# Expert phase: token list by small matmuls, buffers in the output's memory, last shared slice behind the tiles

### Which function is being tuned?

```python
gu_s = x2 @ shared_w_gate_up.T
g_s, u_s = jnp.split(gu_s, 2, axis=-1)
shared_out = jax.nn.silu(g_s) * u_s @ shared_w_down.T
probs = jax.nn.softmax(x2 @ gate_w.T, axis=-1)
topk_vals, topk_idx = jax.lax.top_k(probs, 2)          # of 16 experts
...
gu = jnp.einsum('th,eih->eti', x2, w_gate_up)          # 2 x 128 per expert
g, u = jnp.split(gu, 2, axis=-1)
act = jax.nn.silu(g) * u
out_e = jnp.einsum('eti,ehi->eth', act, w_down)
moe_out = jnp.einsum('eth,te->th', out_e, combine)
return moe_out + shared_out
```

### What does the change do?

The token list comes from comparisons on VectorE and sixteen accumulated matmuls: `in_row[p, n, r]` is one where pair (p, n) has row r of its tile, `in_tile[p, n, t]` is the token's number where it has tile t, and their product over all pairs is the token at each place. The scatter, the buffers for it and the read back go away. The buffers for gathered rows (3, now 5) and for results (3) lie in the memory of the output `f_acc`; the weight ring has 9 places instead of 7. The gathers back of results go to other buffers. `owners` moves from unit 3 to unit 0, `places` from 2 to 1, `inverse` is at 2, the list matmuls stand ahead of unit 4, and the last slice (units 6 and 7) is behind the tiles on every engine.

```diff
-NW, NX, NY = 7, 3, 3
+NW, NX, NY = 9, 5, 3
...
-        xg = sb("xg", [P, NX, DM])
+        xg, yt = f_acc[:, 0:NX, :], f_acc[:, NX:NX + NY, :]
+        in_row = f_acc[:, 0:4, :].rearrange("p i (a n) -> p (i a) n", n=P)
...
-        yg = [sgl[:, 0], sgl[:, 1], af[:, 0], af[:, 1]] + [xg[:, i] for i in range(NX)]
+        yg = [rdn[i][:, j].bitcast(F32) for i in range(2) for j in range(2)]
+        yg += [gu[i][:, 0, 2 * j:2 * j + 2, :].rearrange("p k n -> p (k n)").bitcast(F32) for i in range(2) for j in range(2)]
...
+        FIRST = len(units) - NB
...
-            sp.dma_start(slot_dram.rearrange("(s p) o -> s (p o)", p=P), none[:]).then_inc(none_st, 16)
             sp.wait_ge(owner_done, 1)
-            for t in range(NW - EB):
-                routed(t)
-            sp.wait_ge(sent, 16 * 2 * TT)
-            sp.dma_start(slots[:], slot_dram.rearrange("(s p) o -> s (p o)", p=P)).then_inc(ld_slot, 16)
-            for t in range(NW - EB, NT):
+            for t in range(NT):
                 routed(t)
...
+            def slots():
+
+                pe.wait_ge(in_tiles, 1)
+                for n in range(2 * TT):
+                    last = pe.matmul(px[:, 1, 0:32], in_row[:, n, :], in_tile[:, n, :], start=n == 0, stop=n == 2 * TT - 1)
+                last.then_inc(slot_p, 1)
...
+                if u == 4:
+                    slots()
...
-            pe.wait_ge(ld_slot, 16)
-            pe.transpose(px[:, 1, 0:32], slots[:], ident[0:32, 0:32]).then_inc(slot_t, 1)
+            for u in range(FIRST):
+                shared(u)
             pe.wait_ge(slot_d, 1)
...
             down(NT - 1)
+            if FIRST < len(units):
+                pe.wait_ge(act_d, NT)
+                pe.wait_ge(atl_d, NT)
+            for u in range(FIRST, len(units)):
+                shared(u)
             pe.wait_ge(dnl, EB)
             pe.wait_ge(al_d, len(units))
...
             low(1)
             low(2)
-            pool.wait_ge(at_done, 1)
-            pool.wait_ge(none_st, 16)
-            for n, (i, j) in enumerate(pairs):
-                pool.indirect_dma_start(slot_dram, bass.IndirectOffsetOnAxis(ap=at_u[:, j * TT + i:j * TT + i + 1], axis=0),
-                                        tok[:, i:i + 1], None).then_inc(sent, 16)
-                if n == TT - 1:
-                    low(3)
+            low(3)
             pool.wait_ge(slot_d, 1)
...
+            def inverse():
+
+                every = [P, 2 * TT, 32]
+                then(dve.tensor_tensor(in_tile[:], io[:, 0:32].unsqueeze(1).to_broadcast(every), tile_of[:].unsqueeze(2).to_broadcast(every), ALU.is_equal))
+                for j in range(2):
+                    part = in_tile[:, j * TT:(j + 1) * TT, :]
+                    then(dve.tensor_tensor(part, part, tok.unsqueeze(2).to_broadcast([P, TT, 32]), ALU.mult))
+                every = [P, 2 * TT, P]
+                dve.tensor_tensor(in_row, io.unsqueeze(1).to_broadcast(every), row_of[:].unsqueeze(2).to_broadcast(every), ALU.is_equal).then_inc(in_tiles, 1)
...
-            for u, (e, b) in enumerate(units):
-                if u == 2:
-                    places()
-                elif u == 3:
-                    owners()
...
                 if u == 0:
                     counts()
+                    owners()
+                elif u == 1:
+                    places()
+                elif u == 2:
+                    inverse()
...
                 if b == 1 and e + 2 < EB:
                     low_down(e + 2)
-            dve.wait_ge(slot_t, 1)
-            dve.tensor_copy(slot_u[:], px[:, 1, 0:32]).then_inc(slot_d, 1)
+                if u == 4:
+                    dve.wait_ge(slot_p, 1)
+                    dve.tensor_copy(slot_u[:], px[:, 1, 0:32]).then_inc(slot_d, 1)
```

More of the change, by code:

```diff
@@ L1154, in _, with moe_phase @@
             steps(pool, step)
-def moe_phase(nc, w_gu, w_dn, route_par, xn_dram, slot_dram, y_dram, route_dram, xT, ident, f_acc):
+def moe_phase(nc, w_gu, w_dn, route_par, xn_dram, y_dram, route_dram, xT, ident, f_acc):
     with ExitStack() as ctx:
@@ L1173, in moe_phase @@
         route_idx, route_wt = route[:, :, 0:2], route[:, :, 2:4]
-        par = sb("par", [P, 16 + TT + 32 + P])
-        io, tok, io32, below = (par[:, i:j] for i, j in ((0, 16), (16, 16 + TT), (16 + TT, 48 + TT), (48 + TT, 48 + TT + P)))
+        par = sb("par", [P, TT + 2 * P])
+        tok, io, below = (par[:, i:j] for i, j in ((0, TT), (TT, TT + P), (TT + P, TT + 2 * P)))
         allone = sb("allone", [P, P])
-        none = sb("none", [32, P])
         oh = sb("oh", [P, 2, TT, NR])
@@ L1188, in moe_phase @@
         at_u = sb("at_u", [P, 2 * TT], U32)
+        tile_u = sb("tile_u", [P, 2 * TT], U32)
+        tile_of = sb("tile_of", [P, 2 * TT])
+        row_of = sb("row_of", [P, 2 * TT])
+        in_tile = sb("in_tile", [P, 2 * TT, 32])
         past = sb("past", [P, 32, NR])
@@ L1191, in moe_phase @@
         owner_u = sb("owner_u", [P, 32], U32)
-        slots = sb("slots", [32, P])
         slot_u = sb("slot_u", [P, 32], U32)
-        xg = sb("xg", [P, NX, DM])
+        xg, yt = f_acc[:, 0:NX, :], f_acc[:, NX:NX + NY, :]
+        in_row = f_acc[:, 0:4, :].rearrange("p i (a n) -> p (i a) n", n=P)
         xgT = sb("xgT", [P, 2, DM])
@@ L1199, in moe_phase @@
         rdn = [sb(f"rdn{i}", [P, 2, DM], F32R) for i in range(2)]
-        yt = sb("yt", [P, NY, DM])
-        yg = [sgl[:, 0], sgl[:, 1], af[:, 0], af[:, 1]] + [xg[:, i] for i in range(NX)]
+        yg = [rdn[i][:, j].bitcast(F32) for i in range(2) for j in range(2)]
+        yg += [gu[i][:, 0, 2 * j:2 * j + 2, :].rearrange("p k n -> p (k n)").bitcast(F32) for i in range(2) for j in range(2)]
         NG = len(yg)
@@ L1210, in moe_phase @@
             "gp", "up", "sl_d", "af_d", "ah_d", "al_d", "guh", "gul", "dnh", "dnl"))
-        ld_par, cst, hot, ranked, link, at_done, owner_done, none_st, sent, ld_slot, slot_t, slot_d = (sem(n) for n in (
-            "ld_par", "cst", "hot", "ranked", "link", "at_done", "owner_done", "none_st", "sent", "ld_slot", "slot_t", "slot_d"))
+        ld_par, cst, hot, ranked, link, in_tiles, owner_done, slot_p, slot_d = (sem(n) for n in (
+            "ld_par", "cst", "hot", "ranked", "link", "in_tiles", "owner_done", "slot_p", "slot_d"))
         got = [sem(f"got{i}") for i in range(NX)]
@@ L1259, in _ @@
                 shared(e)
-            sp.wait_ge(cst, 2)
-            sp.dma_start(slot_dram.rearrange("(s p) o -> s (p o)", p=P), none[:]).then_inc(none_st, 16)
             sp.wait_ge(owner_done, 1)
-            for t in range(NW - EB):
-                routed(t)
-            sp.wait_ge(sent, 16 * 2 * TT)
-            sp.dma_start(slots[:], slot_dram.rearrange("(s p) o -> s (p o)", p=P)).then_inc(ld_slot, 16)
-            for t in range(NW - EB, NT):
+            for t in range(NT):
                 routed(t)
@@ L1310, in down, with shared @@
                 matmul3(pe, pd[:, t % 2, :], both(aT, slice(None), t % 2), both(rdn, slice(None), t % 2), True, True).then_inc(dt_p, 1)
-            for u, (e, b) in enumerate(units):
+            def slots():
[3 more added lines that the diff above has]
+                last.then_inc(slot_p, 1)
+            def shared(u):
+                e, b = units[u]
                 x = lambda k: both(xT, slice(None), k, slice(b * L, (b + 1) * L))
+                if u == 4:
+                    slots()
                 if u == 1:
@@ L1330, in _ @@
                 last.then_inc(up, 1)
-            pe.wait_ge(ld_slot, 16)
-            pe.transpose(px[:, 1, 0:32], slots[:], ident[0:32, 0:32]).then_inc(slot_t, 1)
+            for u in range(FIRST):
+                shared(u)
             pe.wait_ge(slot_d, 1)
-            pe.wait_ge(sl_d, len(units))
-            pe.wait_ge(af_d, len(units))
+            pe.wait_ge(sl_d, FIRST)
+            pe.wait_ge(af_d, FIRST)
             turn(0)
@@ L1400, in high_down, with shared @@
                 act.activation(rdn[0][:, t % 2, :], raw_dn[:, n % NW, :], ACT.Copy).then_inc(rdh_d, 1)
-            high(0)
-            high(1)
-            for u, (e, b) in enumerate(units):
+            def shared(u):
+                e, b = units[u]
                 act.wait_ge(gp, u + 1)
@@ L1411, in _ @@
                     high(e + 2)
+            high(0)
+            high(1)
+            for u in range(FIRST):
+                shared(u)
             keep_x(0)
@@ L1421, in _ @@
                     keep_x(t + 2)
+            for u in range(FIRST, len(units)):
+                shared(u)
             for i in range(TT):
                 act.wait_ge(dp, i + 1)
+                if i >= NX:
+                    act.wait_ge(y_st[i - NX], 16 * len(range(i - NX, NT, NY)))
                 act.activation(f_acc[:, i, :], pd[:, i % 2, :], ACT.Copy).then_inc(f_d, 1)
@@ L1466, in _ @@
             dve.memset(allone[:], 1.0).then_inc(cst, 1)
-            dve.memset(none[:], 0.0).then_inc(cst, 1)
             for i in range(2):
@@ L1473, in _ @@
             for j in range(2):
```

(17 more changed lines are left out.)

### What does the profiler show before the change?

One profiled execution on the slowest core, in us unless ns is written; L12 is line 12 of the kernel. 1 busy time (PEld: TensorE's weight loads), 2 busy tenths in 40 slices (PEclk: granted clock), 3 DMA queues, 4 the chain that ended last, 5 costly groups with the idle time before them and its releaser, 6 DMA issues. The chain is left out here.

```text
span 1598.4 us, 25885 instructions
## 1 busy us (share of the span) xinstructions
PE 1436.8 (90%) x8249; PEld 1071.9 (67%) x8249; DVE 1144.9 (72%) x1879; ACT 654.9 (41%) x1230; POOL 797.7 (50%) x657
## 2 busy tenths in 40 slices
PE   4799999999999999999999785998388778999598
PEld 3577877788788877887788574776265433444487
DVE  5797888988978899889888651555688566754132
ACT  4344434433444344333443131552334166757321
POOL 3167566666675766666755634324473222323422
PEclk8899999999999999999999997999599788999799
DMA  5243334323322333333232043996345334431331
GB/s 180 80 135 91 93 111 122 99 89 106 127 86 92 118 113 98 94 103 125 86 106 67 30 137 119 361 395 192 128 149 192 87 101 132 156 114 71 128 109 50
DMA packets 90706, 198.54 MB, mean 124 GB/s; under 512 B 13824, under 2 KB 28032, under 8 KB 90240
## 3 DMA queue, kind: packets, MB, share of 16 engines
q1 hardware_dynamic: 86352, 185.20, 35.9%
q0 software_dynamic: 4272, 12.33, 2.4%
HBM read 167.37 MB, written 34.12 MB: 126 GB/s over the span
## 5 line engine op out<-in xcount | busy, mean ns | idle before, releaser
L925 DVE SCALAR_TENSOR_TENSOR ss_cv<-ss_pp,ss_cpar,ss_cv 128x511 f32<-128x511 f32 (+2 forms) x288 | 214.5, 746 | 28.2 <-ACT ss_cv L775 20.7
L945 DVE TENSOR_TENSOR_SCAN ss_Lm<-ss_daz,ss_id 128x1024 f32<-128x1024 f32 x64 | 194.8, 3043 | 0.4
L73 PE MATMUL ss_pp<-xT,wx 128*128 128x512 f32 x384 | 159.8, 416 | 13.2 <-PEq L62 8.9
L2209 DVE CUSTOM_DVE_ANT_0 at_junk<-at_p,at_mask 128x128 bf16<-128x128 f32 (+3 forms) x256 | 113.4, 483 | 67.8 <-PE at_p L1990 56.3
L74 PE MATMUL ss_pp<-xT,wx 128*128 128x512 f32 x384 | 151.3, 394 | 0.0
L75 PE MATMUL ss_pp<-xT,wx 128*128 128x512 f32 x384 | 150.9, 393 | 0.0
L1093 POOL TENSOR_TENSOR ss_CD<-ss_din,ss_Cc 128x1024 f32<-128x1024 f32 x48 | 121.9, 2541 | 21.6 <-ACT ss_Cc L795 21.6
L1120 POOL TENSOR_TENSOR ss_rstd<-ss_var,ss_half 128x1 f32<-128x1 f32 x64 | 67.4, 1053 | 116.8 <-DVE ss_var L1004 116.2
L2098 ACT ACTIVATE at_PT<-at_p 128x512 f32<-128x512 f32 (+3 forms) x256 | 98.2, 434 | 49.8 <-PE at_p L2009 47.5
L1107 POOL TENSOR_TENSOR ss_z<-ss_zf,ss_z 128x512 fp32r<-128x512 f32 x64 | 102.4, 1601 | 28.6 <-ACT ss_z L841 28.5
L73 PE MATMUL ss_pt<-ss_wo,ss_z 128*128 128x512 f32 x256 | 107.7, 421 | 2.3 <-POOL ss_z L1107 2.3
(11 more groups left out here) (340 smaller groups left out, 3736.7 us busy)
## 6 DMA issues: line engine op xcount, KB each, us to landing
ss_daz<-daz_dram SPq DMA_DIRECT2D x64, 512.0 KB, 3.7
ss_stage<-w_pieces SPq DMA_DIRECT2D x102, 256.0 KB, 2.7
ss_din<-din_dram SPq DMA_DIRECT2D x48, 512.0 KB, 5.2
mo_raw_gu<-w_gu SPq DMA_DIRECT2D x34, 512.0 KB, 5.3
mo_raw_dn<-w_dn SPq DMA_DIRECT2D x35, 256.0 KB, 7.6
y_dram<-mo_yt SPq DMA_DIRECT2D x31, 256.0 KB, 6.5
at_QS<-q_stack SPq DMA_DIRECT2D x16, 384.0 KB, 4.9
at_KS<-k_stack SPq DMA_DIRECT2D x16, 384.0 KB, 7.8
```

The costliest lines, as they stand in the source:

```text
L73: pe.matmul(out, lhs[0], rhs[0], start=start, stop=False)
L925: dve.scalar_tensor_tensor(cv[:, m % 2, i:], pp[:, m % 2, :L - i], cpar[:, m, KC - 1 - i:KC - i], cv[:, m % 2, i:], ALU.mult, ALU.add).the ...
L945: dve.tensor_tensor_scan(Lm[:, j % 2, :], daz[:, j % 2, :], id8[:].rearrange("p h t -> p (h t)"), 0.0, ALU.mult, ALU.add).then_inc(scan, 1)
L2209: dve.tensor_tensor_reduce(junk[:, n % 2, 0:c], p1[:, n % 3, 0:c], mask[:, L - c:L], 1.0, NEG, ALU.add, ALU.max, mx[:, w % 2, i, h:h + 1]) ...
```

### What were the times without the change?

| what | value |
|---|---|
| time, median of 3 runs | 1602.06 us (1600.76 to 1602.91) |
| profiled execution | 1600.2 us, its span 1598.4 us |
| TensorE busy over the span | 1436.8 us (90%) |
| 963 to 976 us: last shared slice, 48 matmuls | TensorE busy 12.67, granted clock 0.88 |
| 976 to 995 us: list, first gathers and turns | TensorE busy 7.41, granted clock 0.64 |
| 995 to 1093 us: 31 tiles | TensorE busy 95.52, granted clock 1.00, DMA engines 0.90 busy |
| one tile inside that stage | gate and up products begin at 1067.94, 1071.19, 1074.43 us |
| shared down products, 96 matmuls | 1093.84 to 1115.85 us, granted clock 1.00 |

### What did the forecast say?

The prediction took TensorE to bound the tiled stage. Its terms, 25.6 us for the earlier first tile, less 13.1 us for the last slice, plus 2 us at the end, gave 14.5 us less: 1587.5 us, range 1582 to 1594.

### Faster or slower?

Change in run time: -1.0%.

The changed kernel took 1586.02 us in the median (1583.17 to 1587.78, 4 runs), the kernel before 1602.49 us in the same measurement (1600.76 to 1604.40, 4 runs). The ratio is 0.9895 with a 95% interval of 0.9877 to 0.9914, so about 16.5 us less. The same two kernels measured again on another occasion gave 0.9908 (0.9891 to 0.9925), about 14.7 us less. Forecast were 1587.5 us, 14.5 us less.

A forecast was written before the change was run, and what follows sets the result against it.

The forecast's parts named there:

- First tile 25.6 us sooner: Start of the tile loop on TensorE: near 969.5 instead of 995.10, so 25.6 us sooner.
- The list matmuls: Sixteen small matmuls on TensorE before the tiles: at most 16 x 0.24 = 3.9 us, taken as 3 us.
- the first six units: Shared units 0 to 5 on TensorE, in front of the tiles: to end near 960.5.
- the rows of the first tile: First gather before the tiles: lands about 6 us after the list's cast, so TensorE idles some 3 us.
- The turns and the two first gate-up products: Transposes and two gate-up products on TensorE after the first gather, before the loop starts near 969.5; 6 us assumed.
- The cast itself: Cast of the token list on VectorE, behind the fifth unit: near 957.5.
- VectorE's part of the list: Comparison arrays on VectorE: some 2.7 us plus 1.5 us for smaller ones, finished near 946, at most 1 us charged.
- The tiles keep their pace: Tiled stage, bounded by TensorE: 31 tiles follow at 3.2 us each with hardly a gap.
- The rival that late weights slow the tiles: Tiled stage: late weights cost 0.6 us per tile, 19 us over 31 tiles, ending at 1606; chance of slower 0.03.
- The last slice paid back with 13.1 us: Behind the loop on TensorE: 48 matmuls take 11.0 us, down products wait another 2.1 us; old 0.5 us hand-over stays.
- The end 2 us shorter: Phase end behind TensorE: result gathers run beneath the added matmuls, about 2.7 us follows instead of 4.8, 2 us gained.
- Three stops as three costs: TensorE before the tiles: stops of 6.17 us before the last slice, 3.85 for the list, 6.77 for the first gather.

### Why was the prediction right?

**The main cause.** The time fell because TensorE no longer waits for the list of tokens. In the kernel before, sixteen indirect writes on GpSimd, the read back from memory and the first gathers in their wake kept TensorE waiting 6.17, 3.85 and 6.77 us, and the list was cast at 979.80 us. With comparisons and small matmuls it was cast at 961.16 us. With the new list, but the last slice in front of the tiles and the buffers for weights and rows as few as before, the first tile started 14.9 us sooner in the expert phase, and the phase took 190.43 us, 13.9 us less than the 204.35 us before; the whole change took 190.24 and 191.39 us in two traces. So the new list carries all of the gain that the traces show, and the later slice and the larger rings together nothing measurable. Two things remain open. In the timed runs the list alone saved 12.3 us (9.8 to 15.0) and the whole change 14.7 us (12.0 to 17.4), which leaves room for a small share of the rest. And the places of the pairs are also worked out sooner in the changed kernel, at 937.8 instead of 942.0 us; what the kernel before would gain from that alone, with its writes kept, was not run.

**First tile 25.6 us sooner.** It came 24.2 us sooner, and that this is so near is in part luck, for errors went against each other. The list matmuls were put at 3 us (and bounded by 16 times 0.24, which is 3.84 us) and took 4.54 us from 946.59 to 951.13 (3.6 us in the three other traces with this list). Behind them the fifth unit ran at the lower clock: its gate products took 5.08 us instead of 2.72 us. So the first six units ended at 964.57 us, about 4 us later than the 960.5 assumed. Against this, the rows of the first tile were there at most 4.4 us after the cast, where 6 us were assumed, so TensorE stood still for 0.99 and 1.12 us instead of 3 us. The turns and the two first gate-up products took 4.6 us, where 6 us were assumed; those products took 3.62 us instead of the 5.43 us of before, where TensorE had stood still much longer in front of them. The cast itself came 3.7 us later than forecast, and 10 us after TensorE had the list, since VectorE does the fifth unit first. An earlier cast would save at most the wait for the gather, 1.12 and 0.76 us in the two traces of the changed kernel.

**VectorE's part of the list.** Put at 2.7 us for the wide comparison; it took 2.29 us, and TensorE waited 0.58 us for it, where at most 1 us was allowed.

**The tiles keep their pace.** They do: 3.24 us each, 98.74 us for all before, 97.60 us after with the hand-over. The rival that late weights slow the tiles did not come about. Taking the rings from nine weights and five rows back to seven and three left the tiles at 98.78 us.

**The last slice paid back with 13.1 us.** The slice and its hand-over took 13.31 us. Two terms were missed. The wait of 2.22 us is followed by products at the lower clock (granted 0.66 in the first 5 us), so the down products took 23.6 instead of 22.0 us. And the wait at the end of the tiles went away, where the forecast let it stay at 0.5 us; it was 0.98 us in the kernel before. With both, the slice was paid back with 13.8 us.

**The end 2 us shorter.** 2.6 us: TensorE's end to the end of the phase fell from 5.95 to 3.39 us. What the forecast did not ask is whether this pays for the move. With the last slice put back in front, TensorE ended 3.3 us sooner, the gathers of results ran out behind it, and the phase took 190.83 us, the same. The forecast's sum was near, but a part of the change that it counted as given is worth nothing.

**Three stops as three costs.** The forecast listed them side by side, though its sum went by end times. They are one chain: with the subtraction for the last slice issued one scatter earlier in the kernel before, the 6.17 us stop vanished, the wait for the list grew from 3.85 to 8.67 us, and the phase was only 1.6 us shorter (ratio 0.9981, 0.9971 to 0.9991, about 3 us).

**The sum.** 14.5 us were forecast. The first trace shows 24.2 less 13.8 and 2.6 more, 13.0 us; the second shows 14.1 us. The timed runs gave 16.5 us (13.8 to 19.7 by the interval) and 14.7 us. So the total was missed by 1.5 and by 0.4 us in the traces, where two traces of one kernel differ by 1.15 us, and it comes out so near because the errors of its terms partly cancel.

### What carries over to other kernels?

Where an engine stops several times in a row, ask which one chain ends last behind all of the stops; removing a single stop gave 1.6 us here, removing the chain 13 to 14. A permutation list for a gather need not go through memory: one-hot comparisons and sixteen small accumulated matmuls gave it 18.6 us sooner than sixteen indirect writes (up to 4.2 us of that may be the earlier start). Moving work behind a loop to cover a latency is only worth the part of the latency that exceeds the hand-over and the slow clock that the move exposes; here they came out about equal, 3.9 us hidden and 3.3 us paid.

### What did the runs show of the hardware?

TensorE's clock fell without a stop of note. The 32 weight loads and short matmuls of the list (32 columns each) kept the engine busy for 3.6 to 4.5 us after waits of 0.22 and 0.58 us, and after that it was at the lower of its two levels, 1.2 instead of 2.4 GHz. In the trace with 4.5 us the fall came before the last of them (granted 0.81 from 946 to 951). The stages of the changed kernel (busy times of TensorE, its weight loads, VectorE, ScalarE and GpSimd, then granted clock, DMA share and GB/s):

```profile
946.00:951.00 5.00, 4.42 (x33) 4.41 (x32) 3.53 (x5) 2.10 (x3) 1.58 (x1) 0.81 1.04 412
951.00:956.00 5.00, 5.00 (x14) 3.94 (x14) 1.33 (x1) 0.00 (x0) 0.78 (x1) 0.50 1.00 352
956.00:964.00 8.00, 8.00 (x37) 6.59 (x36) 1.48 (x3) 1.83 (x3) 2.05 (x2) 1.00 0.14 42
```

The middle line is the one to see: TensorE is busy all of its 5 us and gets half the clock. It cost the gate products 2.4 us (5.08 less 2.72) in this trace and 1.7 us (4.42 less 2.72) in the three others with this list, where the granted clock was 0.66 to 0.67 in the same 5 us. Whether the short matmuls or the small wait in front of them let the clock fall was not tried.

The scatters did not run evenly. Seven were issued at 1.3 us each, then GpSimd stood still for 7.97 us before the eighth and for 3.40 us before the fifteenth, waiting for nothing that the profile shows (5.21 and 2.97 us with the subtraction earlier). The sixteen gathers of results have no such gaps. The reason stays open.

A VectorE instruction of sixteen elements per partition took 2.37 us. In the changed kernel's timeline:

```profile
937.98 2.37 DVE L1522 TENSOR_SCALAR mo_tile_u<-mo_at_u 128x16 uint32<-128x16 uint32 x1
940.38 0.17 DVE L1523 CAST mo_tile_of<-mo_tile_u 128x16 f32<-128x16 uint32 x1
```

```profile
937.91 2.40 POOL L1453 TENSOR_TENSOR mo_gu<-mo_raw_gu,mo_gu 128x1024 fp32r<-128x1024 f32 x1 [7.68 <-ACT mo_gu L1385]
```

It ended when GpSimd's subtraction did, at 940.3; the cast behind it took 0.17 us. The Trainium skill's page "SBUF — State Buffer", section "SBUF: two separate sides", says that VectorE and GpSimd share a port pair under an exclusive lock held for the whole instruction; a VectorE instruction takes part when it runs in a two-port mode or has two inputs in SBUF. If this one ran in a two-port mode, which the profile does not tell, it waited for the lock by that rule, and its end agrees to within 0.1 us. It cost at most the 0.58 us that TensorE waited for the comparisons. Against the kernel before VectorE lost nothing by it, since its subtraction for `mo_dn`, which stood in that place and took 2.48 us, now took 0.68 us.
